# A graph layer's edge loop regrouped: 21-node chunks, weighted one-hots as moving operand, 20 gather slots

### What does this kernel compute?

```python
x_e, y_e = h[src], h[dst]
c = w_comp[etype]
msg = einsum('eb,ebo->eo', c, einsum('ei,bio->ebo', x_e, weight))
x_hat = x_e @ A1_w.T + A1_b
y_hat = y_e @ A2_w.T + A2_b + rel_emb[etype]
a = tanh(relu(sum(x_hat * y_hat, axis=-1) / sqrt(32)))
nei = segment_sum(a[:, None] * msg, dst)
curr = h[src[last edge of each dst]] @ self_loop_weight
h_new = where(in_deg > 0, nei + curr, 0)
out = layernorm(x + relu(h_new))
```

### What does the change do?

Each chunk of 128 edges now has a node range of its own, 21 nodes from the chunk's first. A single one-hot of 21 + 86 rows replaces the two, and its moving operand holds the chunk's 21 q rows and the relation rows, so a chunk takes three lookup matmuls and not six. The scores enter the one-hots: VectorE multiplies a 128 x 21 weighted one-hot by the 16 base coefficients (17 x 21 = 357 columns). The gathered rows are the stationary operand, in four column groups of 32. The result needs no turn before the weights are applied; a one-hot then puts the 6 x 21 places into a window of 128 nodes. There are 20 gather slots. Source indices, destinations and chunk bases come in as additional, rearranged inputs, and the edge metadata is no longer written to DRAM. SP issues six q loads per group, two row loads and one index load. POOL waits for the scatter of the group that used the slot. A chunk of over 21 nodes, or a group of over 128, sends the input to the general path.

```diff
-    WIN = P // 2
-    SLOTS = 10
+    WIN = 21
+    GWIN = P
+    PLACES = FC * WIN
+    KL = WIN + R
+    JB = NB // 4
+    ZC = (JB + 1) * WIN
+    SLOTS = 20
...
-            sp.dma_start(meta_dram.rearrange("(p a) h q c -> p (a h q c)", a=GPP), e_meta.rearrange("p e c -> p (e c)")).then_inc(e_stored, 16)
-            sp.wait_ge(e_cast, 2)
             sp.dma_start(typ_dram.rearrange("(p a) e -> p (a e)", a=GPP), e_typ16).then_inc(e_stored, 16)
+            sp.wait_ge(rel_stored, 16)
+            sp.dma_start(f_rhs[WIN:KL].rearrange("r s c a k -> r (s c) (a k)"),
+                         rel_dram.rearrange("r (o k) -> r o k", o=1).broadcast_to([R, RS * FC, 3 * CK])).then_inc(rel_spread, 16)
...
             def load_q(g, k):
-                for half in range(2):
-                    base = sp.value_load(bases[0:1, bass.ds(2 * g + half, 1)], min_val=0, max_val=N - 1)
-                    sp.dma_start(f_q[half * WIN:(half + 1) * WIN, k].rearrange("p a c -> p (a c)"), q_dram[bass.ds(base, WIN), :]).then_inc(rows_loaded[k], 16)
+                _, base = nc.values_load_multi_w_load_instructions(bases[0:1, bass.ds(BROW * g, FC)], engines=[mybir.EngineType.SP], min_val=0, max_val=N - 1)
+                for c in range(FC):
+                    sp.dma_start(f_rhs[0:WIN, k, c, :, NB:CK], q_dram[bass.ds(base[c], WIN), :].rearrange("n (a c) -> n a c", a=3)).then_inc(rows_loaded[k], 16)
...
+                def load_src(g, slot, use):
+                    sp.wait_ge(gathered[slot], use * (16 * FC) + 16 * FC)
+                    sp.dma_start(f_src[:, slot, :], src_cols[:, bass.ds(g * FC, FC)]).then_inc(src_loaded[slot], 16)
...
-                        sp.wait_ge(u_ready, i * (SLOTS * 2) + (k + 1 - SLOTS) * 2).then_inc(sp_turn, 1)
-                        load_meta(g, k % SLOTS)
-                        load_rows(g - RS, k % RS)
-                        load_q(g - RS, k % RS)
-
+                        sp.wait_ge(vq_ready, g - (RS - 1)).then_inc(sp_turn, 1)
+                        load_rows(g, k % RS)
+                        load_q(g, k % RS)
+                        if k < last:
+                            load_src(g + AHEAD, (k + AHEAD) % SLOTS, i + (k + AHEAD) // SLOTS - 1)
...
-                        slot, use = k % SLOTS, i + k // SLOTS
-
-                        pool.wait_ge(meta_loaded[slot], use * 16 + 16).then_inc(pool_turn, 1)
-                        for c in range(HC if end and k == groups - 1 else FC):
-                            gather(f_x[:, slot, c, 0:D], x, f_meta[:, slot, c, 0:1]).then_inc(gathered[slot], 16)
+                        g = i * SLOTS + k
+
+                        pool.wait_ge(src_loaded[k % SLOTS], (i + k // SLOTS) * 16)
+                        pool.wait_ge(scattered, g - (SLOTS - 1)).then_inc(pool_turn, 1)
+                        for c in range(LASTC if end and k == groups - 1 else FC):
+                            gather(f_x[:, k % SLOTS, c, 0:D], x, f_src[:, k % SLOTS, c:c + 1]).then_inc(gathered[k % SLOTS], 16)
...
+            def lookup(g, k, use):
...
                 for c in range(FC):
-                    out_c = vq_ps[k % 2][:, c, :]
                     for a in range(3):
-                        nc.tensor.matmul(out_c, chunk(f_rT, k, c), rel3[:, a, :], start=(a == 0), stop=False)
-                    for a in range(3):
-                        last = nc.tensor.matmul(out_c[:, NB:CK], chunk(f_dT, k, c), f_q[:, k % RS, a, :], start=False, stop=(a == 2))
+                        nc.tensor.matmul(vq_ps[k % 2][:, c, :], f_oh[:, k % 2, c * P:(c + 1) * P], f_rhs[:, k % RS, c, a, :], start=(a == 0), stop=(a == 2))
+                for c in range(FC):
+                    last = nc.tensor.transpose(s_ps[k % 2][:, c, :], f_oh[0:WIN, k % 2, c * P:(c + 1) * P], ident16[0:WIN, 0:WIN])
                 last.then_inc(vq_ready, 1)
...
+            def scatter(g, k, first):
+
+                if not first:
+                    pe.wait_ge(z_copied, 2 * g - 2)
                 for h in range(2):
...
+                    pe.wait_ge(w_ready, 2 * g + h + 1)
+                    for c in range(HC):
+                        for j in range(4):
+                            lo = 0 if j == 0 else WIN
+                            last = nc.tensor.matmul(z_ps[k % 2][h][j * D:(j + 1) * D, c * ZC + lo:(c + 1) * ZC], f_x[:, k % SLOTS, h * HC + c, 0:D],
+                                                    fw2[:, k % 2, h * HC + c, j * JB * WIN + lo:(j + 1) * JB * WIN + WIN], start=True, stop=True)
+                last.then_inc(scattered, 1)
...
+            def weigh(g, k, first):
+                pe.wait_ge(z_copied, 2 * g + 2)
                 if not first:
...
+                    pe.wait_ge(h_copied, g)
+                for b in range(JB):
+                    nc.tensor.matmul(hw_ps, f_z[:, k % 2, 1 + b].rearrange("p c n -> p (c n)"), wz[:, b, :], start=(b == 0), stop=False)
+                nc.tensor.matmul(hw_ps, f_z[0:D, k % 2, 0].rearrange("p c n -> p (c n)"), ws[:], start=False, stop=True).then_inc(weighed, 1)
+
+            def place(g, k, first):
+                pe.wait_ge(h_copied, g + 1)
+                pe.wait_ge(pl_ready, g + 1)
...
+                nc.tensor.matmul(h_ps, f_h[:], f_pl[:, k % 2, :], start=True, stop=True).then_inc(placed, 1)
...
+            def spread(g, k, first):
+
+                if not first:
+                    dve.wait_ge(scattered, g - 1)
+                nc.vector.tensor_tensor(f_w[:, k % 2, :, 0, :], s_ps[k % 2], f_last[:, bass.ds(g * FC, FC)].rearrange("p (c o) -> p c o", o=1).broadcast_to([P, FC, WIN]), ALU.mult)
                 dve.wait_ge(tanh_ready, g + 1)
...
+                nc.vector.scalar_tensor_tensor(out=f_sa[:], in0=f_th[:, k % 2, :].rearrange("p (c o) -> p c o", o=1).broadcast_to([P, FC, WIN]),
+                                               scalar=0.0, in1=s_ps[k % 2], op0=ALU.max, op1=ALU.mult).then_inc(sa_ready, 1)
+                dve.wait_ge(sa_ready, g + 1)
+                for h in range(2):
+                    chunks = slice(h * HC, (h + 1) * HC)
+                    nc.vector.tensor_tensor(f_w[:, k % 2, chunks, 1:NB + 1, :],
+                                            vq_ps[k % 2][:, chunks, 0:NB].rearrange("p c (b o) -> p c b o", o=1).broadcast_to([P, HC, NB, WIN]),
+                                            f_sa[:, chunks, :].rearrange("p c (o n) -> p c o n", o=1).broadcast_to([P, HC, NB, WIN]), ALU.mult).then_inc(w_ready, 1)
```

More of the change, by code:

```diff
@@ L68, in build @@
     HC = FC // 2
-    HE = HC * P
     GE = FC * P
-    WIN = P // 2
-    SLOTS = 10
+    WIN = 21
[4 more added lines that the diff above has]
+    ZC = (JB + 1) * WIN
+    CW = (NB + 1) * WIN
+    BROW = 8
+    SPAIR = (WIN + 1) // 2
+    SLOTS = 20
     RS = 5
+    AHEAD = SLOTS - RS + 1
     GPP = 3
@@ L82, in build @@
     EQ = 64
-    NHALF = -(-E // HE)
+    CPP = GPP * FC
+    NCH = NG * FC
+    ECOLS = CPP + GPP + 1
+    LASTC = -(-E // P) - (NG - 1) * FC
     FAR = -1
@@ L140, in build @@
         qr = sb("qr", [NPART, NT * D1], F32)
-        q3_flat = sb("q3", [NPART, NT * 3 * D1], BF16)
-        q3 = q3_flat[:].rearrange("p (t a c) -> p t a c", a=3, c=D1)
+        q3_flat = sb("q3", [P, NT * 3 * D1], BF16)
+        q3 = q3_flat[0:NPART, :].rearrange("p (t a c) -> p t a c", a=3, c=D1)
         flag = sb("flag", [1, 1], I32)
-        bases = sb("bases", [1, 2 * NG], I32)
+        wz = sb("wz", [P, JB, D], F32)
         f_src = sb("f_src", [P, SLOTS, FC], I32)
[L148 to L151, removed]
+        f_last = sb("f_last", [P, NCH], F32)
+        f_offi = sb("f_offi", [PLACES, NG], I32)
+        f_off0 = sb("f_off0", [PLACES, NG], I32)
+        f_off = sb("f_off", [PLACES, NG], F32)
+        place_row = sb("place_row", [1, PLACES], I32)
+        place_ni = sb("place_ni", [PLACES, 1], I32)
+        place_n = sb("place_n", [PLACES, 1], F32)
+        f_rows = sb("f_rows", [KL, RS, GE], BF16)
+        f_rhs = sb("f_rhs", [KL, RS, FC, 3, CK], BF16)
         f_x = sb("f_x", [P, SLOTS, FC, D1], F32)
[L153 to L156, removed]
+        f_oh = sb("f_oh", [KL, 2, GE], BF16)
         f_prod = sb("f_prod", [P, FC, D1], F32)
@@ L164, in build @@
         qf3, qr3 = (t[:].rearrange("p (t c) -> p t c", c=D1) for t in (qf, qr))
[L165 to L178, removed]
+        f_wide = q3_flat[:].bitcast(F32)
+        f_w = f_wide[:, 0:2 * FC * CW].rearrange("p (s c b n) -> p s c b n", s=2, c=FC, b=NB + 1)
+        fw2 = f_wide[:, 0:2 * FC * CW].rearrange("p (s c w) -> p s c w", s=2, c=FC)
+        f_dst = f_wide[:, 0:NCH].bitcast(I32)
+        f_next = f_wide[:, NCH:2 * NCH].bitcast(I32)
+        e_dst = acc[0:EP, 0:EW + 1].bitcast(I32)
+        e_typ = acc[0:EP, EW + 1:2 * EW + 1].bitcast(I32)
+        e_row16 = acc[0:EP, 2 * EW + 1:2 * EW + 1 + EW // 2].bitcast(BF16)
+        e_typ16 = acc[0:EP, 2 * EW + 1 + EW // 2:3 * EW + 1].bitcast(BF16)
+        e_down = acc[0:EP, 3 * EW + 1:4 * EW + 1]
+        bases = acc[0:1, 4 * EW + 4:4 * EW + 4 + BROW * NG].bitcast(I32)
```

(235 more changed lines are left out.)

163 lines of the change are left out of this document (71 added, 92 removed).

### Where does the old version spend its time?

One profiled execution on the slowest core, in us unless ns is written; L12 is line 12 of the kernel. 1 busy time (PEld: TensorE's weight loads), 2 busy tenths in 40 slices (PEclk: granted clock), 3 DMA queues, 4 the chain that ended last, 5 costly groups with the idle time before them and its releaser, 6 DMA issues.

```text
span 2101.4 us, 62586 instructions
## 1 busy us (share of the span) xinstructions
PE 1748.5 (83%) x21319; PEld 1095.6 (52%) x21319; DVE 1531.4 (73%) x2963; ACT 566.8 (27%) x1867; POOL 1498.7 (71%) x1583
## 2 busy tenths in 40 slices
PE   2019899989998999999899989999988888888886
PEld 2005555555555555555555555555555555555555
DVE  3127777777777777777777777777777777777774
ACT  1212222222222222222222222222222222222221
POOL 7407777777777777777777777777777777777761
PEclk9559999999999999999999999999999999999996
DMA  2223333333333333333333333343333333333320
GB/s 76 87 64 65 65 64 61 64 65 62 61 65 63 62 62 65 63 61 64 64 63 61 65 64 62 62 65 63 61 61 61 61 61 61 61 61 61 62 41 31
DMA packets 229577, 130.95 MB, mean 62 GB/s; under 512 B 146904, under 2 KB 227766, under 8 KB 229193
## 3 DMA queue, kind: packets, MB, share of 16 engines
q1 hardware_dynamic: 177956, 102.12, 20.2%
q0 software_dynamic: 50016, 25.71, 13.2%
q10 hardware_dynamic: 1566, 2.62, 0.3%
HBM read 123.75 MB, written 6.53 MB: 62 GB/s over the span
## 4 chain that ended last, share of the span: by engine, by line
POOL 53%; issue 19%; PE 16%; DVE 4%; DMA 2%; another core or an unknown queue 2%; SPq 2%; DVEq 0%; POOLq 0%; ACT 0%
POOL f_x L421 53%; PE ps L660 6%; DVE f_u L866 3%; PE ps L678 3%; DMA acc<-in_edge_type 2%; PE ps L638 2%; PE ps L670 2%; PE ps L640 1%; PE ps L730 1%; PE ps L679 1%; SPq L333 1%; PE ps L648 1%; SPq L322 0%; SPq L351 0%
## 5 line engine op out<-in xcount | busy, mean ns | idle before, releaser
L421 POOL DMA_INDIRECT f_x<-in_x,f_meta x1503 | 1426.7, 949 | 535.3 <-issue 454.4
L660 PE MATMUL ps<-f_u,f_s 128*64 128x272 f32 x6252 | 891.6, 405 | 196.4 <-DVE f_u L866 196.4
L866 DVE TENSOR_TENSOR f_u<-ps,f_x 128x1088 f32<-128x1088 f32 (+1 forms) x783 | 984.9, 1286 | 16.0
L660 PEld LDWEIGHTS ps<-f_u,f_s 128*64 128x64 f32 x6252 | 382.1, 136 | 513.6 <-DVE f_u L866 293.7
L638 PE MATMUL ps<-rel,f_rT 86*128 86x49 bf16 x4698 | 275.5, 186 | 104.4 <-DVE f_rT L834 104.4
L529 ACT COPY f_zs<-ps 128x272 f32<-128x272 f32 x522 | 175.9, 389 | 605.2 <-PE ps L660 604.4
L880 DVE TENSOR_TENSOR acc<-acc,ps 32x64 f32 x521 | 112.0, 215 | 298.2 <-PE ps L679 288.0
L638 PEld LDWEIGHTS ps<-rel,f_rT 86*128 86x128 bf16 x4698 | 244.6, 104 | 116.7 <-DVE f_rT L834 104.5
L521 ACT CAST f_s<-ps 128x192 f32<-128x192 bf16 x522 | 141.1, 322 | 576.2 <-PE ps L648 576.2
L678 PE MATMUL ps<-f_zts,wf 128*32 128x128 f32 x2088 | 276.9, 276 | 0.8 <-ACT f_zts L536 0.8
L640 PE MATMUL ps<-f_q,f_dT 128*128 128x33 bf16 x4698 | 268.1, 178 | 0.0
(11 more groups left out here) (91 smaller groups left out, 650.5 us busy)
## 6 DMA issues: line engine op xcount, KB each, us to landing
f_row<-edge_window_row SPq DMA_DIRECT2D x261, 192.0 KB
f_typ<-edge_relation SPq DMA_DIRECT2D x261, 129.0 KB
f_x<-in_x,f_meta POOLq DMA_INDIRECT x1503
f_q<-q_table SPq DMA_DIRECT2D x522, 12.4 KB
f_meta<-edge_meta SPq DMA_DIRECT2D x261, 6.0 KB, 1.7
q_table<-q ACTq DMA_DIRECT2D x2, 870.1 KB
edge_meta<-acc SPq DMA_DIRECT2D x1, 1566.0 KB
out<-qr SPq DMA_DIRECT2D x5, 312.5 KB
```

The costliest lines, as they stand in the source:

```text
L421: return nc.gpsimd.indirect_dma_start(into, None, table, bass.IndirectOffsetOnAxis(ap=index, axis=0))
L660: last = nc.tensor.matmul(z_ps[k % 2][h][w:w + WIN, 0:HALF], f_s[:, k % 2, c, :], fu2[:, k % 2, c, h * HALF:(h + 1) * HALF], start=(pair = ...
L866: last = nc.vector.tensor_tensor(fu[:, k % 2, chunks], w_ps[k % 2][:, chunks, :].rearrange("p c (b o) -> p c b o", o=1).broadcast_to([P, h ...
```

### What were the times without the change?

| what | before |
|---|---|
| time, median of 3 runs | 2105.88 us (2104.09 to 2107.29) |
| profiled execution: time, span | 2103.21 us, 2101.4 us |
| PE matmul busy | 1748.5 us (83%) |
| DVE busy | 1531.4 us (73%) |
| POOL busy, in records of its gathers | 1426.7 us of 1498.7 us |
| idle POOL before gathers | 535.3 us, of which issue 454.4 us |
| DMA | 130.95 MB, mean 62 GB/s |

### What did the forecast say?

GpSimd's 1563 gathers at 1.255 us were taken as the only bound; 60 gathers moved into the prologue, 75 us less about 3 us, take 72 us from 2105.9, giving 2034 us, range 1995 to 2085.

### Faster or slower?

Change in run time: +36.0%.

The changed kernel takes 2864.78 us (median of 4, 2859.94 to 2865.39) beside 2106.31 us for the kernel before: 1.3598 times as long, 95% interval 1.3574 to 1.3621. It was forecast faster, at 2034 us; it is 36% slower.

What follows compares the result with a forecast made beforehand.

Steps and rivals of the forecast that it cites:

- the strongest way to a slower kernel: SyncE's issue in the edge loop: nine transfers per group where there were five; slower overall was given 0.15.
- 0.5 to 0.7 us per transfer: SyncE's issue time for each of a group's nine transfers, held likelier than 0.92 us.
- the rival's price of 8.3 us and 2340 us: SyncE at 0.92 us per transfer: 8.3 us per group, 261 groups plus 180 us, about 2340 us; slower given 0.15.
- the rest of the sum: GpSimd as only bound; 60 gathers moved into the prologue stall, 75 us less about 3 us, so 72 us off 2105.9.
- Its bound: GpSimd in the edge loop: the same 1563 gathers at 1.255 us each, the only bound once VectorE and TensorE are lighter.
- Its gain: In the prologue, 20 slots let GpSimd do 60 more gathers through its 77.5 us stall: 72 us off.
- the 3 us that the sum takes off for small waits: GpSimd's 60 gathers leaving the later queue are 75 us, less about 3 us for small waits.
- the edge loop start earlier without the metadata store: End of the prologue: without storing metadata the loop starts earlier and frees slots in time; no size for the earlier start.
- a row of 45.8 us that names no store: Part of GpSimd's 77.5 us prologue stall that the prediction said shows in the chain as a store, 45.8 us.
- VectorE and TensorE at 5 to 6 us per group: Edge loop: both together fall from 7.2 us per group to 5 to 6 us, which gains nothing by itself.
- the one third of the forecast: TensorE's scatter in the edge loop was to have about a third of the columns.

### Why was the prediction wrong?

**The main cause.** The changed kernel is slower because SyncE needs 10.3 us to issue the loads of one group, and the group waits for them. 261 groups at 10.3 us are about 2690 us; the rest of the 2865 us is the prologue (the first base read comes at 133 us) and the end. With three of each group's six q loads issued by ScalarE, the transfers otherwise the same, the kernel took 2025.8 us. Of the Trainium skill, the page "Perfetto Trace Analysis", section "What DMA-bound means", names this bound: an issuing engine's track that is solid with transfers. The trace agrees for the larger part: the lines of the transfers are 57% of the chain (47, 4, 4 and 2%), while the profile put the DMA engines' busy share in the loop at 0.16; the base reads, another 18%, are no transfers.

**The step that failed.** The forecast named SyncE's issue as the strongest way to a slower kernel, but held 0.5 to 0.7 us per transfer for likelier, 4.5 to 6.3 us for the nine of a group, so that SyncE would stay under GpSimd's 7.5 us. A q load (the 21 rows of one chunk) took 0.77 us, and with the register work between two loads 0.96 us; six of them are 5.8 us, and all nine transfers with the gaps between them some 7.3 us, about GpSimd's own pace. The six base reads (the numbers of the chunks' first nodes, brought into SyncE's registers as addresses for the q loads), some 2.6 us per group, stood in no sum at all; they put SyncE well over that pace. So even the rival's price of 8.3 us and 2340 us was too low. With one base read instead of six, all six loads taking the first chunk's rows, the kernel took 2285.9 us: 2.2 us per group less, and at 8.1 us per group SyncE was still the bound. The trace of the kernel before had shown the term: its two q loads of a group, 0.48 us each, fill 1.80 us with one base read between them.

```profile
1005.02 1.80 SPq L360 DMA_DIRECT2D f_q<-q_table  x2
```

**Why a load cost that much.** The price used for the rival was that of one row load in the prologue, 0.92 us, where the five loads of that line took 0.29 to 0.92 us; in the loop such loads take 0.24 to 0.35 us, and the q load of before took 0.48 us. A guess between these was no measurement of the new layout, in which each row of 198 bytes goes into three pieces of 66 bytes. Copied as whole rows, the six loads took 0.275 us each and the kernel 2044.9 us, without those vectors in its scores; SyncE was still its bound, at 7.2 us per group. It is not the number of pieces: three transfers of 126 such pieces, from a repeated source and with one base, were issued in 0.293 us each, and the kernel took 2024.8 us. What in the layout costs the time stays open. The section "What DMA-bound means" of "Perfetto Trace Analysis" in the Trainium skill advises large descriptors (the pieces of a transfer) for such a bound. The whole rows agree; the 126 small pieces at 0.293 us show that size is not all.

**What was right.** Once SyncE is off the path, the rest of the sum holds. Its bound was GpSimd at 1563 gathers of 1.255 us: with half the q loads on ScalarE's queue, GpSimd did 801 gathers in 1000 us without a wait for indices. Its gain was 72 us from 60 more gathers during the prologue: the same kernel with 10 slots took 2097.4 us, 71.6 us more than with 20, and GpSimd stood for 74.1 us again. The time forecast, 2034 us, is 8 us from the 2025.8 us of that kernel; gathers at 1.248 us and not 1.255 us would make 1563 x 0.007 = 11 us. That 72 and 71.6 agree so closely is in part luck, since the 3 us that the sum takes off for small waits come from no row.

**What did not come.** The forecast had the edge loop start earlier without the metadata store, which it read from a row of 45.8 us that names no store. VectorE's first one-hot of the loop began at 144.9 us in the changed kernel and at 148.6 us before. In the changed prologue SyncE waits 33.0 us for the relation table and then spends 22.6 us on the issue of the first row load. It was early enough for 20 slots: in the kernel with half of the q loads on ScalarE's queue GpSimd waited 3.1 us in all for indices.

```profile
L830 DVE TENSOR_SCALAR f_dT<-f_row,iota_p x6: 408/420/431, 148.6 to 170.6; 128x768 bf16<-128x768 bf16 x6
```

```profile
L830 DVE TENSOR_SCALAR f_oh<-f_rows,iota_p x4: 420/420/435, 144.9 to 169.2; 107x768 bf16<-107x768 bf16 x4
```

**The lighter engines.** The forecast put VectorE and TensorE at 5 to 6 us per group. With half of the q loads on ScalarE's queue the loop did 144 groups in 1000 us (more than the 133.5 gathered, since it used up the slots' lead): VectorE's 617 us are 4.3 us per group, where 782 us for 139 groups made 5.6 us, and TensorE's 853 us are 5.9 us, where 907 us made 6.5 us. TensorE's scatter has 357 columns per chunk where it had 544, about two thirds and not the one third of the forecast. All this brought almost no time of its own, since with 10 slots the relieved kernel is only 0.4% faster than the one before (0.9964, 0.9949 to 0.9978): the gathers are the same.

**TensorE's clock is not the cause.** The granted clock fell from 1.00 to 0.57 in the loop, most of it at 1.2 GHz, the lower of its two levels (1.2 and 2.4 GHz). With half of the q loads moved to ScalarE's queue it was 0.56, and the kernel 839 us faster.

### What carries over to other kernels?

Count the queue that issues the loads as an engine: sum, per turn of the loop, every transfer's issue time with its own layout, the gaps between, and the reads of addresses into registers, and compare the sum with the pace of the other bounds. A price from the prologue, or for another layout, did not serve here; a row of the same layout in the loop does. Where this queue was the bound, a second queue helped at once: moving three transfers per group to ScalarE took the kernel from 2865 to 2026 us. The Trainium skill, page "DMA: Bandwidth & Descriptors", section "Issuing engines are not separate DMA queues", says that this saves only the issuing sequencer's time, usually small beside the transfer; the runs agree with the first half, a q load taking 0.79 us to issue on SyncE and 0.78 us on ScalarE with half on each, and here that time, with the base reads, was the bound.

### What did the runs show of the hardware that was not expected?

A load of 21 rows split in three took SyncE 0.772 us to issue, as whole rows 0.275 us, and a load of 126 pieces with a repeated source 0.293 us. Reading six bases held SyncE for some 2.6 us per group, of which the one memory read for all six was 0.89 us; a read of one base took 0.44 us. TensorE, busy for 853 us of 1000 us in the kernel with half of the loads moved, was granted a clock of 0.56, where the kernel before, busy for 907 us, was granted 1.00.
